# Last states and convolutions by turns, five slots apart, with two buffers of state

## What was changed

`h` gets two buffers for each place in the group, used by turns of rounds. The last states of the first three groups are turned at slots 19, 24, 29 and 34 counted from the start of their own round (that is, at slot 19 and at slots 4, 9 and 14 of the next round), those of the last group as before. The convolutions of the third and fourth group begin at slots 0, 5, 10 and 15 of a round, those of the second as before. Their degrees are summed three slots ahead of the transpose where it was two. `x1` has eleven places in place of ten. The sum on GpSimd that writes a first state waits for the turn of the last state two groups before.

```diff
--- before.py
+++ after.py
@@ -42,19 +42,32 @@
 
 
 
+
     def adjT_slot(o):
-        return ROUND * (o // OCTETS - 1) + 3 + 4 * (o % OCTETS) if o >= OCTETS else None
+        if o < OCTETS:
+            return None
+        if o < 2 * OCTETS:
+            return 3 + 4 * (o % OCTETS)
+        return ROUND * (o // OCTETS - 1) + LAYERS * (o % OCTETS)
+
+    def degree_slot(o):
+        return adjT_slot(o) - (2 if o < 2 * OCTETS else 3) if o >= OCTETS else None
 
     def hT_slot(o):
+        if o < NO - OCTETS:
+            return ROUND * (o // OCTETS + 1) - 1 + LAYERS * (o % OCTETS)
         return ROUND * (o // OCTETS) + ROUND - 2 + o % OCTETS
 
     LAST_SLOT = hT_slot(NO - 1) + 5
-    RAW, KEPT, TINY = 3, 10, 4
+    RAW, KEPT, TINY = 3, 11, 4
     HALVES = ((0, QUAD), (QUAD, BATCH))
     WHOLE = ((0, BATCH),)
 
     def adjT_at(n):
         return [o for o in range(OCTETS, NO) if adjT_slot(o) == n]
+
+    def degree_at(n):
+        return [o for o in range(OCTETS, NO) if degree_slot(o) == n]
 
     def hT_at(n):
         return [o for o in range(NO) if hT_slot(o) == n]
@@ -165,7 +178,7 @@
 
 
 
-        h = sb("h", [P, OCTETS, COLS])
+        h = sb("h", [P, 2, OCTETS, COLS])
         half = sb("half", [P, OCTETS, 2, COLS], F16)
         nat = sb("nat", [P, 2, 2, COLS], F16)
         agg_hi = sb("agg_hi", [P, 2, COLS], F16)
@@ -291,7 +304,7 @@
                 engine.wait_ge(x_in[o % KEPT], 16 * (o // KEPT + (o % KEPT > 0)))
 
         def h_of(n):
-            return h[:, n % OCTETS, :]
+            return h[:, n // ROUND % 2, n % OCTETS, :]
 
         def x1_of(o):
             return x1[:, o % KEPT, :]
@@ -427,7 +440,7 @@
                 wait(pe, h_done, last_step(o) + 1)
                 wait_tile("hT", o, BATCH)
                 for i in range(BATCH):
-                    last = nc.tensor.transpose(ps_l[:, cols(i)], h[:, o % OCTETS, cols(i)], ident[:])
+                    last = nc.tensor.transpose(ps_l[:, cols(i)], h[:, o // OCTETS % 2, o % OCTETS, cols(i)], ident[:])
                 last.then_inc(hT_mm, 1)
 
             def aggregate(s):
@@ -824,7 +837,7 @@
                 for o in hT_at(n - 2):
                     wait(dve, w_done, quads(o))
                     statistics(norms[1], norm_sems[1], o, 0, BATCH)
-                for o in adjT_at(n + 2):
+                for o in degree_at(n):
                     degree(o, WHOLE)
 
                 if is_step(n):
@@ -951,7 +964,7 @@
                 if is_first_layer(n):
 
                     pool.wait_ge(half0_in[n % 2], 16 * turned_back(n))
-                    wait(pool, hT_mm, octet_of(n) - OCTETS + 1)
+                    wait(pool, hT_mm, octet_of(n) - 2 * OCTETS + 1)
                     nc.gpsimd.tensor_tensor(h_of(n), half[:, n % OCTETS, 0, :], half[:, n % OCTETS, 1, :], ALU.add)\
                         .then_inc(h0_sum_done, 1)
 
```

## The program it belongs to

```python
def _L0_gnn_ref(x, adjacency_matrix, alpha, W, b):
    A = adjacency_matrix * alpha[0] + jnp.eye(adjacency_matrix.shape[1], dtype=adjacency_matrix.dtype)
    d = jnp.power(A.sum(axis=2), -0.5)
    norm_A = d[:, :, None] * A * d[:, None, :]
    h = jnp.einsum('bij,bjf->bif', norm_A, x)
    return jax.nn.relu(jnp.einsum('bnf,of->bno', h, W) + b)

def _L1_gnn_ref(x, adj, mask, weight, w_ih, w_hh, b_ih, b_hh):
    A = (adj != 0).astype(x.dtype)
    h = x
    for l in range(weight.shape[0]):          # 5 layers
        m = jnp.einsum('bnd,de->bne', h, weight[l])
        agg = jnp.einsum('bij,bid->bjd', A, m)
        h = _gru_cell(agg, h, w_ih, w_hh, b_ih, b_hh)
    return h * mask[..., None]

x = _layernorm(x + _L0_gnn_ref(x, adj, L0_gnn_alpha, L0_gnn_W, L0_gnn_b), axis=-1)
x = _layernorm(x + _L1_gnn_ref(x, adj, nodemask, ...), axis=-1)
```

## Baseline

| | |
|---|---|
| median of 3 runs | 894.56 us (894.04 to 896.14) |
| the profiled execution, its own time | 896.7 us |
| the profiled execution, span | 894.9 us |
| mean granted clock of TensorE | 0.964 |
| busy: PE (matmul) | 817.1 us, 91% |
| busy: DVE (VectorE) | 739.1 us, 83% |
| busy: POOL (GpSimd) | 628.5 us, 70% |
| busy: ACT (ScalarE) | 577.5 us, 65% |

### Its profile

How to read it: one execution, slowest core, us unless ns; L and a number is a source line. 1 busy time by engine, 2 the same in 40 slices (tenths; PEclk the granted TensorE clock), 3 DMA queues, 4 the chain that set the end, 5 groups by cost and what they waited for, 6 DMA issues and landing times. The chain is left out here.

```text
span 894.9 us, 13585 instructions
## 1 busy us (share of the span) xinstructions
PE 817.1 (91%) x4953; PEld 455.9 (51%) x4953; DVE 739.1 (83%) x888; ACT 577.5 (65%) x705; POOL 628.5 (70%) x448
## 2 busy tenths in 40 slices
PE   5778899999999899999999899999999889999970
PEld 4545455555555455555555455645555444444440
DVE  5775689898889989898889989898989977877763
ACT  2454666666758785766658875766667876566635
POOL 4457776776858986865859996866759975556564
PEclk9697899999999999999999999999999999999985
DMA  9211443253234364343224264443313244233303
GB/s 229 72 24 24 72 93 86 57 109 57 48 68 74 64 157 102 81 96 70 48 52 91 52 156 104 90 96 59 59 37 59 48 104 109 48 71 58 61 0 94
DMA packets 218462, 68.91 MB, mean 77 GB/s; under 512 B 167446, under 2 KB 218396, under 8 KB 218396
## 3 DMA queue, kind: packets, MB, share of 16 engines
q1 hardware_dynamic: 216352, 67.12, 36.1%
q10 hardware_dynamic: 2044, 0.92, 0.4%
HBM read 17.70 MB, written 8.39 MB: 29 GB/s over the span
## 5 line engine op out<-in xcount | busy, mean ns | idle before, releaser
L946 POOL TENSOR_TENSOR diff<-h,n_gate 128x1024 f32<-128x1024 f32 x80 | 195.5, 2444 | 182.9 <-ACT n_gate L611 180.0
L949 POOL TENSOR_TENSOR diff<-diff,z_gate 128x1024 f32<-128x1024 f32 x80 | 212.5, 2656 | 6.3
L834 DVE SCALAR_TENSOR_TENSOR cand<-ps_n,bias_hn,r_gate 128x1024 f32<-128x1024 f32 x80 | 102.5, 1282 | 82.4 <-PE ps_n L390 61.4
L611 ACT ACTIVATE n_gate<-cand,miscT,unscale 128x1024 f32<-128x1024 f32 x80 | 99.2, 1240 | 104.2 <-DVE cand L862 104.2
L840 DVE SCALAR_TENSOR_TENSOR half<-h,half 128x1024 f16<-128x1024 f32 x64 | 147.1, 2298 | 0.0
L640 ACT ACTIVATE z_gate<-ps_rz,bias_rz,unscale 128x1024 f32<-128x1024 f32 x80 | 96.2, 1203 | 76.0 <-PE ps_rz L390 58.8
L549 ACT ACTIVATE x<-x,shift,rstd 128x128 f32<-128x128 f32 x256 | 107.0, 485 | 24.5 <-POOL shift L923 24.5
L620 ACT ACTIVATE r_gate<-ps_rz,bias_rz,unscale 128x1024 f32<-128x1024 f32 x80 | 96.0, 1200 | 40.7 <-PE ps_rz L390 39.9
L862 DVE TENSOR_TENSOR cand<-ps_n,cand 128x1024 f32<-128x1024 f32 x80 | 97.2, 1215 | 28.4 <-PE ps_n L390 28.3
L386 PE MATMUL ps_rz<-half,w_hh_lo 128*128 128x512 f16 x320 | 95.6, 380 | 18.0 <-ACT z_gate L640 12.2
L867 DVE TENSOR_TENSOR h<-n_gate,diff 128x1024 f32<-128x1024 f32 x80 | 105.1, 1313 | 6.2 <-POOL diff L949 6.2
(11 more groups left out here) (108 smaller groups left out, 1367.4 us busy)
## 6 DMA issues: line engine op xcount, KB each, us to landing
out_dram<-x SPq DMA_DIRECT2D x16, 512.0 KB, 4.0
adj_raw<-in_adj_dram SPq DMA_DIRECT2D x15, 512.0 KB, 4.9
x<-in_x_dram SPq DMA_DIRECT2D x15, 512.0 KB, 5.6
nat<-half SPq DMA_TRANSPOSE x64, 4.2
adj_raw<-in_adj_dram SPq DMA_DIRECT2D x2, 256.0 KB, 4.7
x<-in_x_dram SPq DMA_DIRECT2D x2, 256.0 KB, 5.9
weight_in<-in_L_gnn_weight_dram ACTq DMA_DIRECT2D x1, 320.0 KB, 6.4
half<-nat SPq DMA_TRANSPOSE x16, 4.3
```

What stands on the lines that cost most here:

```text
L611: nc.scalar.activation(n_gate[:, (n - 1) % 2, :], cand[:], ACT.Tanh, bias=biasT[:, 2:3], scale=unscale[:, 2:3]).then_inc(n_done, 1)
L834: nc.vector.scalar_tensor_tensor(cand[:], ps_n[:], bias_hn[:], r_gate[:], ALU.add, ALU.mult)\
L946: nc.gpsimd.tensor_tensor(diff[:], h_of(s), n_gate[:, s % 2, :], ALU.subtract).then_inc(diff_done, 1)
L949: nc.gpsimd.tensor_tensor(diff[:], diff[:], z_gate[:, s % 2, :], ALU.mult).then_inc(zdiff_done, 1)
```

## A guess before measuring

TensorE was taken to bound the middle of a round, with GpSimd's overfull first four slots costing 17.5 us at the boundaries. Sum: 894.6 - 17.5 + 4.5 left = 881.6 us; predicted 882 us, range 877 to 890.

## On the chip

New time over old: 0.9944, so faster.

With the change the kernel takes 890.77 us (median of 12 runs, 889.31 to 892.97) against 894.79 us for the kernel before, run beside it: a ratio of 0.9944, 95% interval 0.9930 to 0.9957. It is 0.6% faster, about 5 us by the ratio. The profiled execution took 890.1 us, its span is 888.3 us.

The account below looks back on a forecast made before the run.

Parts of the forecast that it names:

- TensorE bounds the middle: Between round boundaries TensorE's busy time fills the window; it falls short only at the boundaries, 17.5 us lost in all.
- GpSimd then needs about 40 us for four slots of about 41 us: First four slots of a round: after the change GpSimd's work fits, so most of the 17.5 us should go.
- 13 us of gain: At the round boundaries: 13 us counted back of the 17.5 us that TensorE lost there.
- The saving: First four slots of a round: GpSimd's need falls from 52 us to about 40 us.
- its own 11.9 us a slot: GpSimd's work in each of a round's first four slots before the change, against a slot of about 10.3 us.
- The scaling of x and the root of a degree: First four slots of a round: these come into GpSimd's work in place of the moved norm scalings; scaling of x 1.9 us.
- A norm's five steps: GpSimd's small steps scaling a last state's norm, in a round's first four slots: together estimated at 4.3 us.
- Fuller slots in the middle: Single VectorE slots become fuller with last states spread out (pattern beside the masked sum): may cost 1 to 2 us.
- ScalarE's double normalisations: First four slots of a round: ScalarE meets two octets' normalisations in one slot; no size given.
- mean times of 2.66 and 2.70 us for two products: GpSimd's two products on diff in every slot, counted as 5.4 us together.

## Looking back

### Why the prediction was right in its direction and wrong in its size

The kernel took 890.8 us where 882 us was forecast, in a range of 877 to 890 us. A boundary here is the stretch around a change of rounds (slots 17 to 26, 37 to 46 and 57 to 66); the middle is what lies between.

The main cause of the measured gain: the change takes three of the four norm steps of last states off GpSimd in the first four slots of a round. Leaving out all four in the kernel before made it 9 us faster (ratio 0.9896), while leaving out ScalarE's normalisation of the same states made it 2 us faster (0.9981), or up to 5 us (an estimate) if the two stretches of lower clock in that run's profiled execution are taken off: the granted clock was 0.83 over 10 us in two of its three boundaries. The change itself gave 5 us (0.9944): the boundaries became 9.5 us shorter, 3.5 us of it TensorE work that moved to the middle, and the middle became 5.2 us longer, 1.7 us of it new waiting.

- That TensorE bounds the middle and, apart from the start and the end of the kernel, loses time only at the boundaries, and that GpSimd is the engine that holds them: right. The idle time of TensorE at the three boundaries fell from 18.2 to 10.0 us.
- The step that failed: "GpSimd then needs about 40 us for four slots of about 41 us", read as if work that fits leaves no wait, from which 13 us of gain followed. The work was sized rightly: GpSimd was busy for 39.8 us in those four slots. But the slots took 44.0 us, as GpSimd stood idle for 3.8 us of them inside a loop across engines. And the time that TensorE left for them was 39.1 us, not 41: the 41 is four times 10.3 us, close to the mean slot of the whole loop (10.2 us), with its pieces of convolution, its waits and its slow first slots, while TensorE needs 8.67 us for a bare slot. So a deficit of about 5 us a boundary stayed where the prediction saw none.
- The saving was also put too high. The forecast had GpSimd's need fall from 52 to 40 us, though its own 11.9 us a slot gives 47.6 us for four slots; measured, its work fell from 48.2 to 39.8 us, and the four slots from 49.4 to 44.0 us, 5.4 us in place of 12. The scaling of x and the root of a degree, forecast to come into these slots, stood in them before as well. A norm's five steps, estimated at 4.3 us, took 3.6 to 3.9 us there.
- Why the loop is too long: in the last of the four slots GpSimd had no extra work and still took 10.0 us, since the sum that writes the new state, ScalarE's scaling of it (1.06 us), n_gate (1.22 us) and the next diff follow one another. At the third boundary GpSimd had only 33.9 us of work and the four slots still took 41.1 us, where TensorE needs 34.7 us. With the sum put ahead of the two products, and nothing removed, the changed kernel ran at 0.9900 of before in place of 0.9944, 4 us faster; up to 1.7 us of this can be a stretch of lower clock, which the changed kernel's profiled execution had in the third boundary and this one had not. With the sum left out it ran at 0.9787, 14 us faster, with 0.8 us of idle time at the boundaries: the rest of the loss did lie in GpSimd's sum and the chain through it.
- Fuller slots in the middle "may cost 1 to 2 us": 1.7 us of new waiting between the boundaries by slots, 3.6 us more idle time by windows. The size was about right by luck, as the cause was another. The degree was moved one slot ahead while the load of its adjacency stayed, so VectorE waited for the load (28.6 us in 8 waits against 5.6 us in 2) and the candidate, and TensorE, behind it. With the load one slot earlier the waits were gone, the middle by slots, less the work that moved there, was back to its length before (333.8 against 333.7 us), and the ratio was 0.9912; its interval (0.9891 to 0.9933) touches that of the change alone, so the size of that 3 us is known only roughly.
- ScalarE's double normalisations were named but carried no number. They stood just below GpSimd's loop: with the sum left out of the kernel before, ScalarE took 10.17 us a slot, 9.4 us of it work, and 9.6 us of idle time stayed.

What stays open: how much of ScalarE's 2 to 5 us the lower clock took, and what the sum ahead and the load earlier give in one kernel.

### What to carry to other kernels

Before counting a gain from spreading work, compare the engine's load with what the bounding engine needs for those very slots, not with the mean slot. Then follow the loop in order across engines, as work that fits is not yet time that fits: 39.8 us of work took 44.0 us, and a slot without any extra work still took 10.0 us, because one sum stood between an engine and the next gate. Where a consumer moves a slot earlier, its load has to move with it, as each engine runs its program in order and everything behind the waiting operation waits too (4.40 us in one slot here). And when one pile is spread, look for the second limit just under the first.

### What the runs showed of the hardware

VectorE and GpSimd stood in each other's way. The prediction took it in without naming it, by using mean times of 2.66 and 2.70 us for two products that take 2.36 us when nothing disturbs them. VectorE's timeline of the kernel after, while GpSimd ran a product from 294.96 us and the sum of a new state from 298.14 us:

```profile
...
293.51 2.45 DVE L853 SCALAR_TENSOR_TENSOR half<-h,half 128x1024 f16<-128x1024 f32 x1
295.88 1.21 DVE L790 SCALAR_TENSOR_TENSOR agg_lo<-ps_agg,agg_hi 128x1024 f16<-128x1024 f32 x1
297.02 1.21 DVE L875 TENSOR_TENSOR cand<-ps_n,cand 128x1024 f32<-128x1024 f32 x1
298.21 3.13 DVE L880 TENSOR_TENSOR h<-n_gate,diff 128x1024 f32<-128x1024 f32 x1
...
```

The write of `h` (L880, two SBUF operands) started at 298.21 us, just behind GpSimd's sum at 298.14 us, which ended at 300.26 us. It took 3.13 us where its median over the kernel is 1.21 us, that is, the remaining 2.05 us of GpSimd's sum and 1.1 us of its own. GpSimd's product at 294.96 us, behind VectorE's L853 (until 295.96 us), took 3.22 us in place of 2.36. The candidate (L875), which reads PSUM, kept its 1.21 us beside a GpSimd product. The Trainium skill, "SBUF — State Buffer", section "SBUF: two separate sides", says that VectorE and GpSimd share a port pair by an exclusive lock, held for the whole instruction, and that a VectorE operation with two SBUF inputs takes it against a GpSimd operation that reads SBUF; these durations agree.

TensorE's busy time also hides short waits. Pairs of matmuls of 512 columns start 0.43 us apart in a row and are recorded as 0.59 us long, so up to 0.16 us of each gap counts as busy. In line with this TensorE is busy for 817.1 us before and for 811.1 us with the change and no sum, for the same 4953 matmuls. The Trainium skill, "Perfetto Trace Analysis", section "Identifying the Most-Contended Engine", says that the busy share of matmuls is not a good measure of how near the engine is to its limit. Here the distance between slots showed more than the idle time did: without the sum the changed kernel's boundaries became 13.5 us shorter, where their idle time fell by 9.2 us.

TensorE's granted clock fell for short stretches inside boundaries. In the profiled execution of the changed kernel TensorE stood idle for 2.15 us, until 705.41 us, and for some 3.4 us from 706.4 us on the granted clock was at the lower of its two levels (0.50): pairs of matmuls that start 0.43 us apart elsewhere started 0.85 us apart. With ScalarE's normalisation left out of the kernel before, the same happened in two boundaries, which made that run's gain look smaller than the idle time that it removed. A gap of that length was no sure sign: the kernel before has one of 2.1 us in the third boundary and shows 1.00 in every 10 us from 100 to 840 us.
